# Heads 24 to 27 put out by seven block products, their w_o forms made in single steps beside the groups that turn x

### Which function is being tuned?

```python
h_q = (rmsnorm(layernorm(x)) @ w_q.T).reshape(b, lq, H, DH)
h_k = (ctx @ w_k.T).reshape(b, lk, H, DH)
h_v = (ctx @ w_v.T).reshape(b, lk, H, DH)
score = softmax(where(m, einsum('bqhd,bkhd->bhqk', h_q, h_k) + bias, -inf))
attn = einsum('bhqk,bkhd->bqhd', score, h_v).reshape(b, lq, H * DH)
x = x + tanh(g_xattn) * (layernorm(x) + attn @ w_out.T)       # attn @ w_out.T is "putting out"
y = layernorm(x)
x = x + tanh(g_ffn) * (y + y @ W_base.T + b_base + routed low-rank experts(y))
```

### Which lines change?

Turn 7 grows to heads 24 to 27 and joins BY_SEVEN; the standard turns left are 0, 1 and, at the end, 8 (heads 28, 29) and 9 (heads 30, 31). The w_o turn of number SIDE = 2 is made of other buffers (wo_raw and t_sum[0], put out by t_sum[1]) one step at a time in groups 4 to 6, where x is turned; the rest keep their places. The pieces "last" move: before, one stood behind the pieces of each of the heads 26 to 30, ahead of ACT's exponentials; after, two belong to head 30 and three to head 31, and ACT makes their high parts at the end of its work for the head. All eight backs now lie in the last turn's work. PE's wait ahead of the tail, `pe.wait_ge(piece_lo_made, len(split))`, is as it was.

```diff
-TURNS = (2, 2, 4, 4, 4, 4, 4, 2, 2, 2, 2)
-BY_SEVEN = range(2, 7)
+TURNS = (2, 2, 4, 4, 4, 4, 4, 4, 2, 2)
+BY_SEVEN = range(2, 8)
...
-W_TURNS = {2: 0, 3: 1, 8: 2, 9: 3, 10: 4}
+W_TURNS = {2: 0, 3: 1, 8: 3, 9: 4, 10: 5}
+SIDE = 2
+SIDE_STEPS = (S_P1, S_P2, S_P4, S_P5, S_P7, S_P6, S_P3)
+SIDE_AT = {(4, "C"): S_P1, (4, "B"): S_P2, (5, "A"): S_P4, (5, "C"): S_P5, (5, "B"): S_P7, (6, "A"): S_P6,
+           (6, "C"): S_P3}
...
     return [(kind, n - 1, t) for t in range(B) for kind in ("tile", "back")
-            if kind == "tile" or made == 1 + t // HALF]
+            if kind == "tile" or made == 1 + t * min(2, LAST_TURN - 1 - BY_SEVEN[-1]) // B]
...
-        for i in range(C + 1):
-            pieces_at[LAST - 1 - C + i] += [("last", i)]
+        pieces_at[LAST - 1] += [("last", 0), ("last", 1)]
+        pieces_at[LAST] += [("last", 2), ("last", 3), ("last", 4)]
...
+            def load_side():                                  # SP, in group 4
+                for k in (1, 2):
+                    sp.wait_ge(wo_stored[k], 16 * stores(k, SIDE))
+                first_head = FIRST_BY_SEVEN + 2 * PAIRS * SIDE
+                for to, r, c in ((side_a11, 0, 0), (side_a12, 0, 1), (side_a21, 1, 0), (side_a22, 1, 1)):
...
+            def store_side(g, where):                         # SP
+                if (g, where) in SIDE_AT:
+                    i = SIDE_AT[g, where]
+                    sp.wait_ge(form_lo_made, of_side(i))
+                    sp.dma_start(wo_scr[SIDE, i, :, :, :], wo_out[2][:, :, :]).then_inc(wo_stored[2], 16)
...
+            def side_hi(g, where):                            # ACT
...
+                    act.wait_ge(wo_stored[k], 16 * uses)
+                    act.activation(wo_out[k][:, 0, :].bitcast(F32R), side_from[i], ACT.Copy).then_inc(form_hi_made, 1)
...
                 for n in pieces_of(h):                        # ACT, heads
-                    piece_hi(n)
+                    if split[n][0] == "head":
+                        piece_hi(n)
...
                 second_half_rounded(h)
                 if 0 < h and h + 2 < H:
                     exp_scores(h + 2, 1)
+                for n in pieces_of(h):
+                    if split[n][0] == "last":
+                        piece_hi(n)
...
+            def side_lo(g, where):                            # DVE
+                if (g, where) in SIDE_AT:
+                    i = SIDE_AT[g, where]
+                    dve.wait_ge(form_hi_made, of_side(i))
+                    dve.tensor_tensor(wo_out[2][:, 1, :].bitcast(F32R), side_from[i], wo_out[2][:, 0, :],
+                                      ALU.subtract).then_inc(form_lo_made, 1)
...
```

More of the change, by code:

```diff
@@ L113, with in_forms @@
 COUNT = {item: m for m, item in enumerate(WORK)}
+def in_forms(n):
+    return n % 2 == 0 if n < BY_SEVEN[0] else (n - BY_SEVEN[-1]) % 2 == 0
 def done_with(n):
@@ L330, in program, with stores, of_side @@
         wo_out = [t_raw[3], t_sum[0], t_sum[1], t_raw[1]]
+        def stores(k, m):
+            plain = m - (m > SIDE)
+            return plain if k == 3 else 2 * plain + (STEPS if k == 2 and m > SIDE else 0)
         def out_at(m, i):
-            return (3, m) if i == S_P3 else (i % 3, 2 * m + i // 3)
+            if m == SIDE:
+                return 2, stores(2, m) + SIDE_STEPS.index(i)
+            return (3, stores(3, m)) if i == S_P3 else (i % 3, stores(i % 3, m) + i // 3)
+        side_a11, side_a12 = wo_raw[:, 0, :], wo_raw[:, 1, :]
+        side_a21, side_a22 = t_sum[0][:, 0, :], t_sum[0][:, 1, :]
+        side_from = {S_P1: side_a11, S_P2: side_a12, S_P4: side_a22, S_P5: side_a22, S_P7: side_a21, S_P6: side_a22,
+                     S_P3: side_a12}
+        def of_side(i):
+            return STEPS * SIDE + SIDE_STEPS.index(i) + 1
         pieces_at = {h: [("head", h)] for h in STANDARD}
-        for i in range(C + 1):
-            pieces_at[LAST - 1 - C + i] += [("last", i)]
+        pieces_at[LAST - 1] += [("last", 0), ("last", 1)]
+        pieces_at[LAST] += [("last", 2), ("last", 3), ("last", 4)]
         split = [piece for h in STANDARD for piece in pieces_at[h]]
@@ L356, in piece_place @@
                 j = i - FIRST_OF[TURN_OF[i]]
-                if TURN_OF[i] % 2 == 0:
+                if in_forms(TURN_OF[i]):
                     return w_ring[j][:, 0, :].bitcast(F32R), w_ring[j][:, 1, :].bitcast(F32R)
@@ L366, in attn_place @@
             j = h - FIRST_OF[TURN_OF[h]]
-            both = forms if TURN_OF[h] % 2 == 0 else attn_std
+            both = forms if in_forms(TURN_OF[h]) else attn_std
             return both[:, 2 * j, :], both[:, 2 * j + 1, :]
@@ L513, in load_wo @@
             def load_wo(m, r):
-                if m in (0, W_BEFORE_X):
+                if m in (0, SIDE + 1):
                     for i in range(STEPS):
-                        sp.wait_ge(t_lo_made[i], (0 if i == S_P1 else 1) + m // W_BEFORE_X)
+                        sp.wait_ge(t_lo_made[i], (0 if i == S_P1 else 1) + (m > SIDE))
                     sp.wait_ge(first_t_lo, 2)
@@ L521, in load_wo @@
                     if r == 1:
-                        sp.wait_ge(wo_stored[3], 16 * m)
+                        sp.wait_ge(wo_stored[3], 16 * stores(3, m))
                 first_head = FIRST_BY_SEVEN + 2 * PAIRS * m
@@ L527, in load_wo @@
                                  src.rearrange("q p n -> p q n")).then_inc(wo_loaded, 16)
+            def load_side():
[3 more added lines that the diff above has]
+                for to, r, c in ((side_a11, 0, 0), (side_a12, 0, 1), (side_a21, 1, 0), (side_a22, 1, 1)):
+                    src = w_o[first_head + c:first_head + c + 2 * PAIRS - 1:2, :, r * D // 2:(r + 1) * D // 2]
+                    sp.dma_start(to.rearrange("p (q n) -> p q n", q=PAIRS),
+                                 src.rearrange("q p n -> p q n")).then_inc(wo_loaded, 16)
+            def store_side(g, where):
[3 more added lines that the diff above has]
+                    sp.dma_start(wo_scr[SIDE, i, :, :, :], wo_out[2][:, :, :]).then_inc(wo_stored[2], 16)
             def store_wo(m, steps):
@@ L536, in wait_forms_stored @@
                 for k, s in enumerate(wo_stored):
-                    sp.wait_ge(s, 16 * (1 if k == 3 else 2) * len(BY_SEVEN))
+                    sp.wait_ge(s, 16 * stores(k, len(BY_SEVEN)))
             def load_form(n, i):
@@ L568, in load_first @@
                 sp.wait_ge(form_lo_made, STEPS * len(BY_SEVEN))
-                sp.wait_ge(wo_stored[3], 16 * len(BY_SEVEN))
+                sp.wait_ge(wo_stored[3], 16 * stores(3, len(BY_SEVEN)))
                 wait_stored(X_FIRST)
@@ L589, in _ @@
                     store_wo(W_TURNS[g - 1], (S_P6, S_P7, S_P4, S_P3))
+                store_side(g - 1, "B")
+                if g == 4:
+                    load_side()
                 if g > 2 and g in W_TURNS:
@@ L614, in _ @@
                         store_wo(W_TURNS[g], (S_P1, S_P2, S_P5))
+                    store_side(g, "A")
                     for t in places:
@@ L625, in _ @@
                         store_c21(g, t)
+                    store_side(g, "C")
                     if g == 0:
@@ L919, in wo_hi @@
                     act.activation(wo_out[k][:, 0, :].bitcast(F32R), wo_from[i], ACT.Copy).then_inc(form_hi_made, 1)
+            def side_hi(g, where):
+                if (g, where) in SIDE_AT:
+                    i = SIDE_AT[g, where]
+                    if i in (S_P1, S_P2, S_P4):
+                        act.wait_ge(wo_loaded, 64 * (SIDE + 1))
+                    else:
+                        act.wait_ge(form_summed, 4 * SIDE + (S_P5, S_P7, S_P6, S_P3).index(i) + 1)
+                    k, uses = out_at(SIDE, i)
+                    act.wait_ge(wo_stored[k], 16 * uses)
+                    act.activation(wo_out[k][:, 0, :].bitcast(F32R), side_from[i], ACT.Copy).then_inc(form_hi_made, 1)
             def copy_x(b):
@@ L980, in _ @@
                     wo_hi(W_TURNS[g], (S_P1, S_P2, S_P5))
+                side_hi(g, "A")
                 for t in range(PLACES):
@@ L984, in _ @@
                 next_hi(g, S_P7)
+                side_hi(g, "C")
                 for t in range(PLACES):
@@ L987, in _ @@
                 next_hi(g, S_P4)
+                side_hi(g, "B")
                 if g in W_TURNS:
@@ L1278, in ln_stage @@
                 if g == GROUPS - 1:
-                    dve.wait_ge(wo_stored[0], 32 * len(BY_SEVEN))
+                    dve.wait_ge(wo_stored[0], 16 * stores(0, len(BY_SEVEN)))
                     dve.wait_ge(mask_loaded, 16)
@@ L1310, in wo_lo @@
                                       ALU.subtract).then_inc(form_lo_made, 1)
+            def side_lo(g, where):
+                if (g, where) in SIDE_AT:
+                    i = SIDE_AT[g, where]
+                    dve.wait_ge(form_hi_made, of_side(i))
+                    dve.tensor_tensor(wo_out[2][:, 1, :].bitcast(F32R), side_from[i], wo_out[2][:, 0, :],
+                                      ALU.subtract).then_inc(form_lo_made, 1)
```

(16 more changed lines are left out.)

### What did one profiled run look like?

How to read it: one execution, slowest core, us unless ns; L and a number is a source line. 1 busy time by engine, 2 the same in 40 slices (tenths; PEclk the granted TensorE clock), 3 DMA queues, 4 the chain that set the end, 5 groups by cost and what they waited for, 6 DMA issues and landing times. The chain is left out here.

```text
span 829.6 us, 13347 instructions
## 1 busy us (share of the span) xinstructions
PE 819.0 (99%) x4310; PEld 692.2 (83%) x4310; DVE 543.6 (66%) x1301; ACT 454.1 (55%) x1098; POOL 443.9 (54%) x321
## 2 busy tenths in 40 slices
PE   9999999999999999999999999999999999999997
PEld 7788888888888888888888898888888888888876
DVE  6976486924443495747574567877777777666774
ACT  4745364646354554636363676677667665545332
POOL 0186436361625355443611566877776776464365
PEclk9999999999999999999999999999999999999999
DMA  7465769866363628697769798878788778542011
GB/s 253 148 218 200 271 228 355 298 237 226 127 217 138 216 70 298 213 326 254 279 254 318 256 372 256 281 256 294 261 288 274 273 257 282 189 133 64 1 38 64
DMA packets 105827, 186.35 MB, mean 225 GB/s; under 512 B 8480, under 2 KB 50592, under 8 KB 105760
## 3 DMA queue, kind: packets, MB, share of 16 engines
q1 hardware_dynamic: 105760, 185.52, 64.8%
HBM read 114.71 MB, written 70.78 MB: 224 GB/s over the span
## 5 line engine op out<-in xcount | busy, mean ns | idle before, releaser
L716 POOL TENSOR_TENSOR w_lo<-w_raw,w_hi 128x1024 fp32r<-128x1024 f32 x33 | 82.0, 2483 | 195.0 <-ACT w_hi L860 194.9
L995 ACT ACTIVATE probs<-probs,neg_max 128x128 f32<-128x128 f32 x256 | 99.3, 391 | 43.8 <-DVE neg_max L1408 43.4
L752 POOL TENSOR_TENSOR probs<-probs,prob_scale 128x512 f32<-128x512 f32 x64 | 66.7, 1042 | 85.5 <-DVE prob_scale L1419 83.6
L860 ACT ACTIVATE w_hi<-w_raw 128x1024 fp32r<-128x1024 f32 x59 | 62.4, 1059 | 70.6 <-PE extra L1700 58.9
L1698 PE MATMUL chain<-t_hi,w_hi 128*128 128x512 f32 x256 | 100.0, 391 | 0.0
L1700 PE MATMUL chain<-t_hi,w_lo 128*128 128x512 f32 x256 | 99.6, 389 | 0.0
L1699 PE MATMUL chain<-t_lo,w_hi 128*128 128x512 f32 x256 | 99.6, 389 | 0.0
L744 POOL TENSOR_TENSOR full_bias<-mask_bias,pos_bias 128x1024 f32<-128x1024 f32 x32 | 76.5, 2390 | 35.3 <-DMA pos_bias<-in_bias 17.7
L1698 PE MATMUL extra<-t_hi,w_hi 128*128 128x512 f32 x192 | 74.9, 390 | 0.0
L1699 PE MATMUL extra<-t_lo,w_hi 128*128 128x512 f32 x192 | 74.7, 389 | 0.0
L1700 PE MATMUL extra<-t_hi,w_lo 128*128 128x512 f32 x192 | 74.7, 389 | 0.0
(11 more groups left out here) (219 smaller groups left out, 2076.3 us busy)
## 6 DMA issues: line engine op xcount, KB each, us to landing
w_ring<-wo_scr SPq DMA_DIRECT2D x35, 512.0 KB, 5.7
kT<-k_scr SPq DMA_DIRECT2D x32, 512.0 KB, 4.2
qT<-q_scr SPq DMA_DIRECT2D x32, 512.0 KB, 5.3
v<-v_scr SPq DMA_DIRECT2D x32, 512.0 KB, 4.8
v_scr<-dve_out SPq DMA_DIRECT2D x48, 256.0 KB, 4.2
k_scr<-dve_out SPq DMA_DIRECT2D x48, 256.0 KB, 2.4
q_scr<-dve_out SPq DMA_DIRECT2D x48, 256.0 KB, 4.1
wo_scr<-t_sum SPq DMA_DIRECT2D x20, 512.0 KB, 3.4
```

The costliest lines, as they stand in the source:

```text
L716: pool.tensor_tensor(w_lo[i][:, :], w_from[i][:, :], w_hi[i][:, :].bitcast(F32), ALU.subtract).then_inc(w_lo_made[i], 1)
L752: pool.tensor_tensor(probs[p][:, a:b, :], probs[p][:, a:b, :], prob_scale[:, p, a:b].unsqueeze(2).broadcast_to([P, HALF, P]), ALU.mult).th ...
L860: act.activation(w_hi[i][:, :], w_from[i][:, :], ACT.Copy).then_inc(w_hi_made[i], 1)
L995: ins = act.activation(probs[p][:, b, :], probs[p][:, b, :], ACT.Exp, bias=neg_max[:, p, b:b + 1], scale=-1.0, accum_out=sums[:, p, b:b + 1])
```

### What were the times without the change?

| what | us |
|---|---|
| time, median of 3 (832.2 to 833.53) | 832.74 |
| the profiled execution's own time | 831.42 |
| its span | 829.6 |
| PE busy in the span | 819.0 (99%) |
| DVE busy | 543.6 (66%) |
| ACT busy | 454.1 (55%) |
| POOL busy | 443.9 (54%) |

### What was predicted before the run?

The prediction took PE to set the time where the change acts: 832.74 - 2.7 (matmuls saved) + 7.4 (wait ahead of the tail) = 837.4 us. It predicted 837.3 us, between 834.3 and 840.0.

### Faster or slower?

The kernel now needs 0.96% more time.

| | before | after |
|---|---|---|
| time, median of 6 (range) | 832.18 (831.52 to 833.53) | 840.11 (839.03 to 840.51) |
| span of the profiled execution | 829.6 | 838.0 |
| PE busy | 819.0 | 819.1 |
| matmuls in the trace | 4310 | 4298 |

The kernel became slower by 7.9 us: ratio 1.0096, 95% interval 1.0086 to 1.0106. It lies 0.1 us above the predicted range. Twelve matmuls are gone, and still PE's busy time did not fall.

What follows compares the result with a forecast made beforehand.

Steps and rivals of the forecast that it cites:

- what PE saves: Standard turns replaced by a seven-block turn: 96 matmuls become 84, twelve fewer at 0.225 us each, 2.7 us saved.
- The wait ahead of the tail: Before the tail's first matmul: PE waits 7.4 us after its last attention product for copy, splits and the third piece's load.
- The side turn in groups 4 to 6: In groups 4 to 6: its copies, low parts and sums fit beside the fully busy PE and cost nothing.
- the other direction: In groups 4 to 6: a side step stalls the in-order queues and holds PE some microseconds more; no separate chance.
- The tail's 57 us move as a whole: In the tail: nothing can start without all pieces, so its 57 us shift later as a whole.
- The strongest way to the other side: Ahead of the tail: earlier load, overlapping copies, closing gaps; wait under 2.5 us, time about 832 us; within 0.2% had chance 0.06.

### Why was the prediction right in direction and too small in size?

The main cause of the slowdown is the place where the last pieces of weights are made. The change moved the three last ones behind ACT's copy of PE's last attention product, and PE waits for all pieces before it starts the tail. With that move alone, and nothing else of the change, the kernel took 841.66 us against 832.08, 9.6 us more. With everything else of the change kept, but the pieces loaded into four places instead of two and made at the start of ACT's work for heads 30 and 31, it took 830.39 us, 1.7 us less than before. The forecast had this cause and its direction right. Two of its terms were wrong in size: what the wait costs behind itself, forecast as nothing, and what PE saves, forecast as 2.7 us.

- The wait ahead of the tail, forecast as 7.4 us from the durations of each step, was right: the distance from the start of the last attention product to the tail's first matmul grew from 0.81 to 8.19 us, by 7.38, and the chain in the trace has the forecast steps in the forecast order. That the two numbers agree to 0.02 us is luck: counted from the product's end, as the forecast did, the chain took 7.13 us (the load 2.6 where 3.0 was put in), and the other 0.24 is an overlap that was lost, as the tail's first matmul used to start before that end.
- The side turn in groups 4 to 6 was forecast to cost nothing. It cost nothing that the traces show: DVE rose from 38.01 to 46.34 us of the 90 between 190 and 280 us, PE stayed at 90.00, and the first scores began at 452.03 us against 451.99. So a stall of PE in groups 4 to 6, which the forecast named as the other direction, did not come.
- "The tail's 57 us move as a whole" is the first step that failed. The tail took 60.07 us instead of 57.96. During the 7.1 us in which PE stood idle the granted clock fell from 1.00 to 0.50, that is from 2.4 to 1.2 GHz, and it stayed there until 783.4 us, 5.5 us into the tail; the first twelve matmuls started 0.43 us apart (0.59 behind the very first) instead of 0.23. With 28 matmuls, whose result nobody reads, put into the wait the tail took 57.92 us, and the kernel 838.35 us instead of 840.11. The forecast priced a wait of PE at its length and left out what the clock makes of it. The Trainium skill, "TensorE: Matmul & The Clock Gate", section "Wait — 56ns, not 53.3ns?", gives a start-to-start distance of 426.7 ns for 512 columns at 1.2 GHz and 215.7 ns at 2.4 GHz. The trace agrees on the first (0.42 to 0.43 us). For the second it shows 0.22 to 0.23 us, some 5% more, and that is the price to use here.
- The saving of PE, forecast as 12 matmuls or 2.7 us, is the second step that failed: the matmuls went, but the forecast put the feeding of PE in the last heads at nothing, and the saving came through only in part. Up to the last attention product the changed kernel was 1.1 us ahead. PE's waits for DVE's additions grew from 1.0 to 2.3 us, one of them to 1.4 us in head 31: ACT stood 4.2 us waiting for the load of head 31's piece, which had to follow the late pieces of head 30 through two places, and DVE's rest and its additions queued behind ACT's copy. With two more places to load the pieces into, and nothing else altered, that wait went to 0.3 us, and the stretch from the first scores to the last attention product took 2.1 us less than before. The last 0.6 us to the full 2.7 are 0.3 of such waits (1.3 instead of 1.0) and 0.3 that no run assigns. In another trace of the same program up to this point, the one with the 28 matmuls behind it, the wait was 0.6 us, so its 1.4 us belong to the one execution.

In sum the forecast had -2.7 and +7.4, or +4.7, from a time before of 832.74 us (832.18 by all six executions); the two traces have -1.1, +7.4 and +2.1, or +8.4, and the medians +7.9. The range reached up to 840.0 and the median is 840.11. The forecast's 837.3 us is 0.1 under its own sum.

The strongest way to the other side, that the wait shrinks below 2.5 us because the steps overlap, did not come. The high and low parts of two pieces did overlap, yet POOL's first low part (1.3 us), the load (2.6), the last high part (0.6) and the last low part (1.3) stand in a row.

### What carries over to other kernels?

When work is moved to the end of a stage, look for the wait that needs all of it, and follow the last item back through its buffers: a third item in two places brings a whole load into the chain. Price a long wait of TensorE with its length and with what follows: here 7.1 us of idle time cost another 2.1, and 5.0 us another 1.7. What twelve matmuls fewer are worth is found in their distance from start to start, and only if the engines that feed the last stretch keep their pace.

### What did the runs show of the hardware?

The granted clock falls within the wait and comes back only well into the work behind it. In the changed kernel PE fell idle at 770.8 us; the granted clock was 1.00 up to 773 us, 0.64 on average in the next microsecond, and 0.50 from 774 us to the tail's start at 777.93 and on to 783.4. With two more places to load the pieces into, a wait of 5.0 us was enough: PE fell idle at 769.9 us, the granted clock was 0.50 from 773.0 us to the tail's start at 774.9, and the starts of its first twelve matmuls lay 0.36 to 0.59 us apart. With 28 matmuls in the wait, 0.7 us of idle time were left, and the clock stayed at 1.00. The longest wait of PE listed for the kernel before is 1.6 us, and its granted clock is 1.00 throughout.

PE's busy time hides this. It was 819.0 us before and 819.1 after although twelve matmuls had gone, because the twelve at half clock are listed with 0.63 us each instead of 0.39 and cover 5.28 us instead of 2.81.
